# A fused wavelet, attention and feed-forward kernel: other instruction orders on TensorE, VectorE and ScalarE

**Trace summary.** The page is one execution under the profiler, slowest core; times in us unless marked ns, Lnnn a source line. Parts: engine busy times, 40 slices in busy tenths (PEclk is TensorE's granted clock), DMA queues, the critical chain, the costliest instruction groups (busy, mean ns, idle before and its releaser), DMA issues.

```text
span 1019.2 us, 29450 instructions
## 1 busy us (share of the span) xinstructions
PE 948.6 (93%) x10530; PEld 602.5 (59%) x10530; DVE 760.9 (75%) x1814; ACT 463.9 (46%) x941; POOL 251.7 (25%) x345
## 2 busy tenths in 40 slices
PE   5666999999999999999999999999999999999988
PEld 3443655656566665656566565656656566665556
DVE  6677687877878787777878777777778877786751
ACT  2543445454454445445454545445454544544431
POOL 3423131230414123141402214140221404031000
PEclk9797999999999999999999999999999999999999
DMA  8321301212122121312212131221213121101001
GB/s 228 100 74 37 88 8 50 86 40 77 53 59 57 46 84 39 88 42 61 69 32 84 39 97 35 64 71 31 81 39 97 35 79 38 41 18 30 18 9 41
DMA packets 73227, 60.20 MB, mean 59 GB/s; under 512 B 13600, under 2 KB 73184, under 8 KB 73184
## 3 DMA queue, kind: packets, MB, share of 16 engines
q1 hardware_dynamic: 70784, 58.14, 20.2%
q10 hardware_dynamic: 2400, 1.49, 0.6%
HBM read 33.63 MB, written 6.49 MB: 39 GB/s over the span
## 4 chain that ended last, share of the span: by engine, by line
issue 60%; PE 19%; POOL 14%; DVE 5%; ACT 1%; POOLq 1%; DMA 0%; ACTq 0%; DVEq 0%
PE pF L638 8%; POOL turned L2337 5%; POOL h_bias L2310 3%; POOL roped L2341 2%; POOL rs L2304 2%; POOL rs L2299 2%; PE pF L622 1%; PE pM L595 1%; PE pO L432 1%; PE pA L558 1%; PE pO L586 1%; PE pF L651 1%; PE pO L622 1%; PE pF L675 1%; PE pF L432 1%
## 5 line engine op out<-in xcount | busy, mean ns | idle before, releaser
L638 PE MATMUL pF<-a0h,w 128*128 128x396 f16 x1024 | 339.5, 332 | 4.9 <-DVE turned L1804 4.6
L638 PE MATMUL pF<-a0l,w 128*128 128x396 f16 x1024 | 337.2, 329 | 0.0
L638 PEld LDWEIGHTS pF<-a0h,w 128*128 128x128 f16 x1024 | 99.1, 97 | 83.2 <-issue 14.0
L2304 POOL TENSOR_TENSOR rs<-ve,half 99x1 f32<-99x1 f32 x64 | 35.0, 547 | 411.7 <-DVE ve L1868 411.7
L1312 ACT ACTIVATE ET<-pA,back 99x792 f32<-99x792 f32 x128 | 116.1, 923 | 44.5 <-PE pA L561 44.3
L638 PEld LDWEIGHTS pF<-a0l,w 128*128 128x128 f16 x1024 | 99.8, 97 | 54.6
L1344 ACT ACTIVATE a1h<-pF 128x396 f16<-128x396 f32 x128 | 64.0, 500 | 134.7 <-PE pF L638 134.7
L1821 DVE TENSOR_REDUCE mx<-pA 99x16 f32<-99x1584 f32 x64 | 113.6, 1774 | 0.4 <-PE pA L538 0.4
L2299 POOL TENSOR_TENSOR rs<-ve,half 128x1 f32<-128x1 f32 x64 | 35.4, 554 | 234.7 <-DVE ve L1724 234.7
L1884 DVE SCALAR_TENSOR_TENSOR a1l<-pF,a1h 128x396 f16<-128x396 f32 x128 | 70.1, 557 | 18.5 <-ACT a1h L1344 18.5
L2337 POOL TENSOR_TENSOR turned<-turned,sinT 128x396 f32<-128x396 f32 x64 | 61.5, 961 | 73.9 <-DVE turned L1804 73.9
(11 more groups left out here) (204 smaller groups left out, 2049.5 us busy)
## 6 DMA issues: line engine op xcount, KB each, us to landing
X<-in_x_dram SPq DMA_DIRECT2D x128, 128.0 KB, 2.2
X<-in_x_dram SPq DMA_DIRECT2D x64, 112.0 KB, 2.1
h_prev<-h SPq DMA_DIRECT2D x64, 99.0 KB
out_dram<-ob SPq DMA_DIRECT2D x64, 99.0 KB
X<-in_x_dram SPq DMA_DIRECT2D x64, 96.0 KB, 2.1
h_tok<-h_blk SPq DMA_DIRECT2D x192, 25.0 KB
qMl<-ql SPq DMA_DIRECT2D x128, 24.8 KB, 1.9
qMh<-qh SPq DMA_DIRECT2D x124, 24.8 KB, 1.9
```

What stands on the lines that cost most here:

```text
L638: mm = pe.matmul(pF[m % 2][:, 0:N], w1[:, c, m * 128:(m + 1) * 128], part[:, c, :], start=(c == 0 and part is a0h), stop=(c == C1 - 1 and ...
L2304: nc.gpsimd.tensor_tensor(rs2[0:T, :], ve2[0:T, :], half[0:T, :], ALU.pow).then_inc(rstd2, 1)
```

**Starting point.**

| what | value |
|---|---|
| median of three runs | 1023.27 us (1021.44 to 1024.72) |
| the profiled execution's own time | 1021.31 us |
| its span | 1019.2 us |
| mean granted TensorE clock | 0.987 of full speed |
| TensorE matmul busy | 948.6 us (93%) |
| VectorE busy | 760.9 us (75%) |
| ScalarE busy | 463.9 us (46%) |
| GpSimd busy | 251.7 us (25%) |

**Task.**

```python
y = swapaxes(x, 1, 2)
for _ in range(2):
    y = afb1d_low(y, h0)                 # stride-2 filter with 8 taps: 375 -> 191 -> 99
h = swapaxes(y, 1, 2)                    # 64 x 99 x 256

n = layernorm(h)                         # no weights, eps 1e-5
q, k, v = rope(n @ Wq.T), rope(n @ Wk.T), n @ Wv.T      # 16 heads of 16
att = softmax(einsum('bhqd,bhkd->bhqk', q, k) / 4)
h = h + einsum('bhqk,bhkd->bhqd', att, v) @ Wu.T + bu

n = layernorm(h)
a = relu(s0 * (concat([n, -n]) @ sign(k0))) * 2         # 512 -> 1024
a = relu(s1 * (a @ sign(k1))) * 2                       # 1024 -> 1024
out = h + s2 * (a @ sign(k2))                           # 1024 -> 256
```

**Change tried.** The calls stay, in another order on three engines, in the prologue, in group 1, in the steady loop and in the last group. In the loop:

- at the group's edge `scores(g, 0)` and `project(n-1)` stand two or three pieces of layer 2 later on TensorE;
- near the end of a pass `max_turn(n+3)` stands ahead of `qk(g+1, 3)`, `qk(g+1, 0)` ahead of `scores_T(g, 3)`, and `layer1(f, 7, 4, 6)` ahead of `attend(g, 3)`;
- in the middle, turns, values and z_turns change places with pieces of layer 1;
- on VectorE `rope(g+1, 0)` and `rope(g+1, 1)` stand ahead of work that they followed, `spread_top(n)` stands after the last `low`, and `stats1`, `center1`, `center2`, `low`, `finish` and `y2_low` are moved by a place or two;
- on ScalarE `zT_copy`, `high1`, `h_copy`, `exp` and `high_part` are moved by a place or two.

The prologue and groups 0 and 1 become one written list for each engine. In it the three `keep_clock` calls ahead of the first queries and keys are gone, two clearing writes go from GpSimd to VectorE, GpSimd's spreading of the projection weights stands ahead of the first rotations, and some calls change places. Cut to the core (middle of the loop, group 1 and the last group in the same manner):

```diff
 # TensorE, steady(g, ahead), the edge
                 layer2_T(f - 1, 0, 0, 2)
                 layer2_T(f - 1, 0, 2, 4)
-                scores(g, 0)
                 layer2_T(f - 1, 0, 4, 6)
+                layer2_T(f - 1, 0, 6, 8)
+                pe.wait_ge(lo1, C2 * f)
+                layer2_T(f - 1, 1, 0, 2)
                 pe.wait_ge(y2_lo, n - 1)
                 project(n - 1)
                 pe.wait_ge(o_cut, n)
                 y1_turn(n + GB)
-                layer2_T(f - 1, 0, 6, 8)
-                pe.wait_ge(lo1, C2 * f)
-                layer2_T(f - 1, 1, 0, 2)
+                layer2_T(f - 1, 1, 2, 4)
+                scores(g, 0)
                 pe.wait_ge(y1_low, n + GB + 1)
                 values(n + GB - 1, GB - 1, pO)
-                layer2_T(f - 1, 1, 2, 4)
+                layer2_T(f - 1, 1, 4, 6)
                 pe.wait_ge(v_copied, n + GB)
                 dwt(g + 1, 1)
                 y2_turn(n - 1)
-                layer2_T(f - 1, 1, 4, 6)
                 layer2_T(f - 1, 1, 6, 8)
                 layer0(f, 0, True, True, True)
...
 # TensorE, steady(g, ahead), the end of a pass
                 qk(g + 1, 2, pF[1])
+                layer1(f, 6, 4, 6)
+                max_turn(n + 3)
                 qk(g + 1, 3, pO)
-                max_turn(n + 3)
-                layer1(f, 6, 4, 6)
                 layer1(f, 6, 6, 8)
                 layer1(f, 7, 0, 2, True)
                 layer1(f, 7, 2, 4)
                 pe.wait_ge(h2_done, n + 2)
                 y2_turn(n + 1)
+                qk(g + 1, 0, pO)
                 scores_T(g, 3)
-                qk(g + 1, 0, pO)
                 pe.wait_ge(y2_lo, n + 2)
                 project(n + 2)
                 pe.wait_ge(turn_done, 4 * g + 7)
                 values(n + GB + 2, 2, pO)
                 qk(g + 1, 1, pF[0])
+                layer1(f, 7, 4, 6)
                 attend(g, 3, True, ahead, True)
-                layer1(f, 7, 4, 6)
...
 # VectorE, steady(g, ahead), the end of a pass
                 y2_low(n + 1, 1)
+                rope(g + 1, 0, True)
                 low(pF[0], hi1, C2 * f + 7, a1h, a1l, 6, lo1)
-                rope(g + 1, 0, True)
                 residual(n + 2, 2, g, True, True)
                 stats2(n + 2, 2)
+                rope(g + 1, 1, True, pF[0])
                 center2(n + 2, True)
-                rope(g + 1, 1, True, pF[0])
...
 # TensorE, the prologue
                 weight_max_turn(1)
-                keep_clock(pO, 1)
                 pe.wait_ge(y1_low, 2)
                 y1_turn(2, pM)
                 weight_max_spread(1)
-                keep_clock(pO, 2)
                 pe.wait_ge(y1_low, 3)
                 y1_turn(3, pM)
-                keep_clock(pO, 2)
...
 # VectorE, the prologue
+            nc.vector.memset(qMh[:, :, :, :], 0.0).then_inc(q_cleared, 1)
+            nc.vector.memset(qMl[:, :, :, :], 0.0).then_inc(q_cleared, 1)
...
 # GpSimd, front0
-                nc.gpsimd.memset(qMh[:, :, :, :], 0.0).then_inc(q_cleared, 1)
-                nc.gpsimd.memset(qMl[:, :, :, :], 0.0).then_inc(q_cleared, 1)
```

More of the change, by code:

```diff
@@ L258, in wait_apart, with groups @@
             eng.wait_ge(semaphore, count)
[L263 to L268, removed]
+        def groups(eng, first, group, steady, last):
+            first()
             with eng.Fori(2, NG - 2) as g:
@@ L1153, in last @@
                 project(n + 1)
-                layer1(f, 5, 4, 6)
                 layer1(f, 5, 6, 8)
@@ L1169, in last, with first @@
                 project(n + 2)
+                layer1(f, 7, 4, C1)
                 attend(g, 3, False, False, True)
-                layer1(f, 7, 4, C1)
                 pe.wait_ge(h2_done, n + 3)
                 y2_turn(n + 2)
-            groups(pe, front0, group, steady, last)
+            def first():
+                weight_max_turn(0)
+                pe.wait_ge(wavA_copied, len(WAV_WIN))
+                dwt(0, 0, pX[0])
+                dwt(0, 1, pX[1])
+                weight_max_spread(0)
+                turn_weight(2)
+                pe.wait_ge(h_copied, 1)
+                y1_turn(0, pM)
+                dwt(0, 2, pX[2])
+                pe.wait_ge(fit_done, 4)
+                dwt(0, 3, pX[3])
+                pe.wait_ge(y1_low, 1)
+                y1_turn(1, pM)
+                pe.wait_ge(h_copied, 2)
+                weight_max_turn(1)
+                pe.wait_ge(y1_low, 2)
+                y1_turn(2, pM)
+                weight_max_spread(1)
+                pe.wait_ge(y1_low, 3)
+                y1_turn(3, pM)
+                qk(0, 2, pQK0[2])
+                qk(0, 3, pQK0[3])
+                qk(0, 0, pQK0[0])
+                qk(0, 1, pQK0[1])
+                pe.wait_ge(h_copied, GB)
+                dwt(1, 0)
+                pe.wait_ge(fit_done, 8)
+                values(0, 0, pV0[0])
+                pe.wait_ge(h_copied, 3)
+                values(1, 1, pV0[1])
+                pe.wait_ge(h_copied, GB + 1)
+                dwt(1, 1)
+                pe.wait_ge(y1_low, GB)
+                values(2, 2, pV0[2])
+                pe.wait_ge(v_copied, 1)
+                values(3, 3, pV0[3])
+                pe.wait_ge(h_copied, GB + 2)
+                y1_turn(GB)
+                pe.wait_ge(turn_done, 4)
+                scores(0, 0)
+                pe.wait_ge(v_copied, GB)
+                turn_projection(0, pF[0])
+                pe.wait_ge(v_copied, 2)
+                turn_projection(1, pF[1])
+                pe.wait_ge(y1_low, GB + 1)
+                y1_turn(GB + 1)
+                max_turn(0)
+                scores_T(0, 0)
+                pe.wait_ge(w_low, 5)
+                dwt(1, 2, pF[1])
+                pe.wait_ge(w_low, 4)
+                keep_clock(pF[0], 2)
+                attend(0, 0, True, True, False)
+                scores(0, 1)
+                keep_clock(pF[0], 4)
+                pe.wait_ge(o_cut, 1)
+                y1_turn(GB + 2)
+                max_turn(1)
+                keep_clock(pF[0], 1)
+                scores_T(0, 1)
+                pe.wait_ge(h_copied, GB + 3)
+                values(GB, 0, pF[1])
+                pe.wait_ge(v_copied, 3)
+                project(0)
+                pe.wait_ge(v_copied, GB + 1)
+                dwt(1, 3, pF[1])
+                keep_clock(pF[0], 2)
+                attend(0, 1, True, True, False)
+                scores(0, 2)
+                pe.wait_ge(h2_done, 1)
+                y2_turn(0)
+                keep_clock(pF[0], 4)
+                pe.wait_ge(o_cut, 2)
+                y1_turn(GB + 3)
+                max_turn(2)
+                keep_clock(pF[0], 1)
+                scores_T(0, 2)
+                pe.wait_ge(h_copied, GB + 4)
+                values(GB + 1, 1, pF[1])
+                pe.wait_ge(y2_lo, 1)
+                project(1)
+                keep_clock(pF[0], 2)
+                attend(0, 2, True, True, False)
+                scores(0, 3)
+                pe.wait_ge(h2_done, 2)
+                y2_turn(1)
+                pe.wait_ge(v_copied, GB + 2)
+                qk(1, 2, pQK1[2])
+                pe.wait_ge(o_cut, 3)
+                values(GB + 2, 2, pO)
+                max_turn(3)
+                qk(1, 3, pQK1[3])
+                pe.wait_ge(v_copied, GB + 3)
+                dwt(2, 0)
+                scores_T(0, 3)
+                pe.wait_ge(y2_lo, 2)
+                project(2)
+                qk(1, 0, pQK1[0])
+                qk(1, 1, pQK1[1])
+                attend(0, 3, True, True, False)
+                pe.wait_ge(h2_done, 3)
+                y2_turn(2)
+                pe.wait_ge(o_cut, GB)
+                y1_turn(2 * GB)
+                pe.wait_ge(y2_lo, 3)
+                project(3)
+                pe.wait_ge(y1_low, 2 * GB + 1)
+                values(2 * GB - 1, 3, pO)
+                pe.wait_ge(v_copied, 2 * GB)
+                dwt(2, 1)
+                scores(1, 0)
+                y2_turn(3)
+                layer0(0, 0, False, True, True)
+                layer0(0, 1, False, True, True)
+                layer0(0, 2, False, True, True)
+                layer0(0, 3, False, True, True)
+                layer0(0, 4, False, True, True)
+                layer0(0, 5, False, True, True)
+                layer0(0, 6, False, True, True)
+                layer0(0, 7, False, True, True)
+                second()
@@ L1177, in _ @@
+            groups(pe, first, group, steady, last)
         @block.scalar
@@ L1462, in steady @@
                 o_round(n - 1, True)
+                zT_copy(f - 1, 0, not isinstance(g, int) or g >= 3)
                 norm1(n + GB, 0)
@@ L1571, in last @@
                 y2_high(n - 1, 3, f, True)
-                zT_copy(f - 1, 0, not isinstance(g, int) or g >= 3)
                 zT_copy(f - 1, 1, False)
@@ L1606, in last, with first @@
                 y2_high(n + 2, 2, g, True)
-            groups(act, front0, group, steady, last)
+            def first():
+                h_copy(0, 0, 0, False, pX[0])
```

(218 more changed lines are left out.)

336 lines of the change are left out of this document (107 added, 229 removed).

**Forecast.** TensorE's nearly gapless list was taken to set the time from 160 to 945 us. From 1023.3 us, 8 us for the rotation waits and 2.5 us at the edge gave 1012.8, say 1013 us, range 1007 to 1020.

**Outcome.** Change in run time: -0.54%.

The median falls from 1023.55 us to 1017.52 us (1015.50 to 1018.53, four executions each); the ratio is 0.9946 with a 95% interval of 0.9925 to 0.9966. The profiled execution of the changed kernel took 1018.53 us, its span is 1016.4 us and the mean granted clock 0.983.

A forecast was written before the change was run, and what follows sets the result against it.

The forecast's parts named there:

- the two waits of 0.3 us a pass on rotated queries and keys: TensorE, 160 to 945 us: 8.2 us of waits should go, as TensorE issues maxima and keys' matmuls earlier; counted 8 us.
- mostly moved and not won: Group's edge: 10.3 us of waits mostly stay, as a VectorE and ScalarE chain feeds layer 0; 2.5 us taken as won.
- The prediction's risk, new waits in the middle: Middle of a pass: moves open 0.5 us waits twice a pass (13 us), lower clock 3 us: 1029 us; slower 0.07.
- Nothing net: Prologue: GpSimd's rotations and maxima come somewhat earlier, but without filling matmuls the granted clock may be lower; no net change.

**Why the prediction was right, and where its sum was too large.**

The forecast was 1013 us, 10.5 us faster, from 1007 to 1020; measured were 1017.5 us, 6.0 us faster. The direction and the place were right, the size was not. A pass below is the loop's time from one group's first layer 0 matmul to the next one's: 58.97 us before, 58.73 us after. That the time lies well inside the range is in part luck: all 10.5 us were counted in the loop, and some 3 us came there. About 2 us came from the passes ahead of and behind the loop, where nothing was counted, and the last 1 us lies outside the stretch from the first layer 0 to the last one, where executions differ by more than that.

**The main cause of the gain.** The end of a pass won it: TensorE turns the row maxima and multiplies the keys earlier, VectorE rotates the keys a place earlier, and the two waits of 0.3 us a pass on rotated queries and keys go. With these lines alone put into the kernel before, a pass took 58.56 us, 0.41 us less, and the kernel 1016.5 us, as much of a gain as the whole change. In the whole change the edge adds about 0.15 us a pass and the middle gives back about 0.30: 0.41 + 0.15 - 0.30 = 0.26, and 0.24 were measured. The prediction named this mechanism, and the waits did go, all 8.2 us of them.

**The step that failed: waits added up as time won.** The prediction took TensorE's list to set the time and counted 8 us for these two waits, 0.62 us a pass, as if each microsecond of waiting were one of time. Alone they gave 0.41 us a pass, 5.3 us in 13 passes. The first wait lies ahead of the third sequence's output projection, and that projection started 0.34 us earlier when the end of a pass alone was changed. The second lies behind it. From there to the next layer 0 the pass is not set by TensorE's list but by a chain: the variance of the normalisation on VectorE, the reciprocal root and the last key rotations on GpSimd, the rounding of the keys and behind it that of the attention output `o` on ScalarE, the low part of `o` on VectorE, the last projection, the next normalisation. From the third projection's start to layer 0 it takes 15.91 us before, 15.84 us with the end of a pass alone and 15.70 us in the changed kernel. A second step failed with it: the sum put the middle of a pass at nothing (new waits there were named only as the way to a slower kernel), and the middle gave back 0.30 us a pass, about 4 us in 13.

**What held the chain.** Two arms meet at the low part of `o`: GpSimd's key rotations with ScalarE's two roundings, and VectorE's own list behind the fourth sequence's attention output. In the changed kernel they end 51.41 and 51.31 us into the pass, so moving one alone could win little. With the attention output 0.4 us earlier the first arm still ended at 51.40, and the pass stayed at 58.73 us. With one of GpSimd's key rotations earlier the first arm ended at 50.57, but VectorE's list at 51.71, and the pass grew to 58.90 us. With both they ended at 50.57 and 51.00, the pass took 58.24 us and the kernel 1010.6 us. VectorE's list grew because GpSimd held it up: VectorE's small step `den` (the denominators of the softmax, 16 columns) takes 0.15 to 0.18 us alone, but when GpSimd is in a rotation it ends only when that has ended. It took 0.28 us in the changed kernel, 0.69 us when the attention output came earlier, 0.92 us when only GpSimd's rotation was moved and 0.22 us with both. So the earlier key rotations on VectorE could not pay in full: GpSimd's list, which the change left alone in the loop, still waited for the third sequence's variance (2.15 us idle) with the first keys from VectorE at hand, and then ran its rotations just when VectorE and ScalarE needed to go on.

**The edge.** The prediction said that the waits on the keys and on the attention output at the group's edge were mostly moved and not won, with 0.2 us a pass to be won. That held: of 0.82 us a pass none is gone, TensorE now waits 0.89 us, for the attention output (0.31), the normalised tokens (0.21) and their low part (0.37). The new order of the edge is worth about 0.15 us a pass: from the start of the last projection to layer 0 it takes 6.12 us before and 5.97 us after, with one piece of layer 2 less between the turn of the normalised tokens and layer 0. This is read from the traces; no run changed the edge alone with all its inputs in time. What the prediction missed is why the scores had to move: ScalarE's new order makes the queries 1.6 us later in a pass, and the eight transfers that lay them out follow. With the edge alone put back to its old place the kernel took 1046.6 us, since TensorE then stood 2.16 us a pass for those transfers.

**What the middle of a pass gave back.** The prediction's risk, new waits in the middle, came in a form that no list of waits shows. The second sequence's attention output starts 0.31 us later in a pass (23.74 against 23.43 us) and the third projection at 43.02 us, where the end of a pass alone gives 42.72 us, though the same matmuls stand ahead of both and none of TensorE's waits in that stretch is listed. These are pauses of 0.1 us and less. Summed from start to start over the 252 matmuls ahead of that attention output (mean of six passes), layer 0's own matmuls take 0.10 us more, the turns of layer 2's result 0.08, the values 0.04, and the steps from one kind of call to another 0.08. At such a step the start can come later in either kernel: from a piece of layer 1 to the transposed scores 0.26 us after the last one, where it is 0.17 within layer 1. The profile models TensorE's ends 0.33 us behind the start, and that covers such a pause. The Trainium skill's page "TensorEngine Tiling (Array Packing)", section "Key Properties", says that a change of tiling mode drains the engine; the 0.09 us at those places agree with a cost there, but which of the moves make up the 0.31 us was not tried.

**The prologue.** "Nothing net" held: with the old prologue under the new loop the kernel took 1017.25 us, against 1017.52. The 2.3 us by which the changed kernel's layer 0 first started later cannot be put down to its prologue: with the old one it started at 101.00 us in one execution and at 103.37 us in another, with a granted clock from 50 to 60 us of 0.84 in the first and 0.68 in the second. Of the changed kernel's 5.06 us between the first and the last layer 0, 0.83 us lie in the first interval (most of them are there under the old prologue too, 60.14 against 60.89 us, so they come from the lists behind it) and 1.30 us in the last two; these parts were not tested apart.

**What to carry to other kernels.**

A wait that goes is time won only if what it held up leads to the next thing that sets the pass: measure a period between two fixed points, and look which operation's start moves along with it. Where two arms end within 0.1 us of each other there, as here, each moved alone won nothing and both together 0.49 us a pass: look for the second arm before moving the first. One engine's operation can hold another's without any wait in the list, as GpSimd's rotations held 16 columns on VectorE for five times their time; compare one line's duration from place to place before moving work. A call that stands "later than needed" may be what covers another engine's slower order, so undo such parts together.

**What the runs showed of the hardware that was not expected.**

VectorE's `den`, with two operands in SBUF, ends 0.02 to 0.08 us after the GpSimd operation (two SBUF operands) that runs beside it, whatever is left of that: 0.15 to 0.18 us alone, 0.28, 0.69 and 0.92 us beside one. The Trainium skill's page "SBUF — State Buffer", section "Who interferes with whom", says that a VectorE instruction with two SBUF inputs contends with a GpSimd instruction that reads SBUF, that the pair of ports they share is an exclusive lock, and that the order of issue decides who blocks. These runs agree for a GpSimd that came first; the other order was not looked at.

The eight transfers of the query part were issued in 5.2 us, so the last left some 4.6 us after the first; the scores could start about 6.5 us after the first one's issue (515.84 to 522.39 us with the edge put back). In this kernel, with one queue for all eight, the number of transfers in the layout sets how early the queries must be ready.
